# Moving the residual update of a row group ahead of the next group's convolution in a macaron block with a state space layer

**Profile.** One profiled execution on the slowest core, in us unless ns is written; L12 is line 12 of the kernel. 1 busy time (PEld: TensorE's weight loads), 2 busy tenths in 40 slices (PEclk: granted clock), 3 DMA queues, 4 the chain that ended last, 5 costly groups with the idle time before them and its releaser, 6 DMA issues.

```text
span 688.5 us, 11429 instructions
## 1 busy us (share of the span) xinstructions
PE 632.9 (92%) x3756; PEld 530.4 (77%) x3756; DVE 511.7 (74%) x1430; ACT 319.6 (46%) x577; POOL 306.8 (45%) x240
## 2 busy tenths in 40 slices
PE   0998899999997998999999999986988999999997
PEld 0777788988986976677686776845877889889887
DVE  3999877779896439687786877869799586586652
ACT  3653523524534436665466655653554435335322
POOL 1488674556624444333433344340153643644542
PEclk9999999999998999999999999999999999999999
DMA  9200200000000000000000000000000000000000
GB/s 337 90 2 1 69 2 1 1 1 1 1 0 1 1 1 0 1 1 2 0 0 0 0 0 0 0 1 0 1 1 1 0 31 0 30 0 0 30 1 31
DMA packets 6968, 11.12 MB, mean 16 GB/s; under 512 B 1040, under 2 KB 5904, under 8 KB 6544
## 3 DMA queue, kind: packets, MB, share of 16 engines
q1 hardware_dynamic: 6928, 10.63, 4.4%
HBM read 8.53 MB, written 2.10 MB: 15 GB/s over the span
## 4 chain that ended last, share of the span: by engine, by line
PE 59%; DVE 27%; issue 8%; ACT 2%; POOL 1%; SPq 1%; DVEq 0%; POOLq 0%; ACTq 0%
PE bank L1440 38%; PE bank L1585 16%; DVE work L813 5%; PE bank L1446 4%; DVE x L885 2%; DVE work L492 1%; DVE equal L586 1%; DVE work L610 1%; DVE work L855 1%; DVE equal L594 1%; DVE workr L720 1%; DVE work L598 1%; DVE work L588 1%; DVE equal L583 1%; DVE stats L503 1%
## 5 line engine op out<-in xcount | busy, mean ns | idle before, releaser
L1300 POOL TENSOR_TENSOR workr<-work,workr 128x512 fp32r<-128x512 f32 x64 | 102.3, 1599 | 163.4 <-ACT workr L995 163.3
L1585 PEld LDWEIGHTS bank<-wd,workr 128*128 128x128 f32 x768 | 102.6, 195 | 5.0
L1585 PE MATMUL bank<-wd,workr 128*128 128x256 f32 x768 | 104.6, 287 | 0.0
L1440 PE MATMUL bank<-workr,wg 128*128 128x512 f32 (+1 forms) x384 | 101.0, 398 | 1.1 <-DVE work L610 0.8
L1440 PE MATMUL bank<-workr,wu 128*128 128x512 f32 (+1 forms) x384 | 98.3, 391 | 0.0
L995 ACT ACTIVATE workr<-work 128x512 fp32r<-128x512 f32 x64 | 40.4, 630 | 105.1 <-PE bank L1585 61.5
L1446 PE MATMUL bank<-cst,work 128*128 128x128 f32 (+1 forms) x368 | 57.6, 281 | 32.2 <-DVE work L492 18.4
L1440 PEld LDWEIGHTS bank<-workr,wu 128*128 128x128 f32 x384 | 72.8, 190 | 15.6
L610 DVE SCALAR_TENSOR_TENSOR work<-work,bank 128x512 f32<-128x512 f32 x64 | 43.7, 683 | 52.0 <-PE bank L1440 23.1
L1446 PEld LDWEIGHTS bank<-cst,work 128*128 128x128 f32 (+1 forms) x368 | 43.2, 146 | 47.9 <-issue 30.6
L1440 PEld LDWEIGHTS bank<-workr,wg 128*128 128x128 f32 x384 | 69.1, 191 | 13.3 <-DVE work L610 1.2
(11 more groups left out here) (151 smaller groups left out, 1145.8 us busy)
## 6 DMA issues: line engine op xcount, KB each, us to landing
x<-in_u SPq DMA_DIRECT2D x4, 512.0 KB, 6.6
out<-x SPq DMA_DIRECT2D x3, 512.0 KB, 3.0
work<-in_wg SPq DMA_DIRECT2D x1, 1024.0 KB, 5.6
staged<-in_wu SPq DMA_DIRECT2D x1, 1024.0 KB, 7.7
staged<-in_wd SPq DMA_DIRECT2D x1, 1024.0 KB, 12.5
work<-in_win SPq DMA_DIRECT2D x1, 640.0 KB, 3.6
work<-in_de SPq DMA_DIRECT2D x1, 512.0 KB, 11.0
work<-in_ue SPq DMA_DIRECT2D x1, 512.0 KB, 11.7
```

The costliest lines, as they stand in the source:

```text
L1300: gp.tensor_tensor(gus[:, LO, n % 2, :], gu[:, n % 2, :], gus[:, HI, n % 2, :].bitcast(fp32), ALU.subtract)\
L1440: last = nc.tensor.matmul(out, lhsT, rhs, start=n == 0, stop=n == len(pairs) - 1)
L1585: last = nc.tensor.matmul(o, lhsT, rhs, start=u % NU == 0 and m == 0 and g % 2 == 0, stop=u == NU - 1 and m == 2, skip_group_check=True)
```

**Starting point.**

| quantity | value |
|---|---|
| time, median of 3 | 690.45 us |
| time of the profiled execution | 690.26 us |
| its span | 688.5 us |
| PE busy | 632.9 us, 92% |
| DVE busy | 511.7 us, 74% |
| ACT busy | 319.6 us, 46% |
| POOL busy | 306.8 us, 45% |
| chain that ended last, by engine | PE 59%, DVE 27%, issue 8%, ACT 2% |

**Reference program.**

```python
zxbcdt = u @ W_in.T                       # u = layernorm(x)
z, xBC, dt = ...                          # 512 | 640 | 8 columns
for k in range(4): conv = conv + conv_w[:, k] * xpad[:, k:k + L, :]
xBC = silu(conv)
dt = softplus(dt + dt_bias)
y = ssd_scan(x * dt[..., None], A * dt, B_ssm, C_ssm, block_len=64) + D_param[:, None] * x
y = rmsnorm_grouped(y * silu(z), norm_w)  # y * rsqrt(mean(y*y) + eps) * norm_w
return y @ W_out.T                        # added to the rows x
```

**Patch.** It touches the queue of VectorE alone. All steps of `norm` that are left after `state_of(k)` now run in a row there, ahead of `scan_in(k + 1)`; right after that comes `residual(b - 1)` with its sums, ahead of the convolution of p=0. The calls of `norm` in and after that convolution go, and so do the two steps of `sizes` in `residual`; `chains` makes two steps of `sizes`.

```diff
                 def chains():
-                    for _ in range(2):
-                        sizes()
-                        norm()
+                    sizes()
+                    sizes()
...
-                norm()
+                while norm.n < norm.count:
+                    norm()
                 scan_in(k + 1)
+                if prev:
+                    ch.wait(norm.last)
+                    residual(b - 1)
                 if front:
                     conv(f, r, 0, chains)
                 weights_of(k + 1, 1)
-                norm()
                 gated(k, q, 0)
-                norm()
-                while norm.n < norm.count:
-                    chains()
-                if prev:
-                    ch.wait(norm.last)
-                    residual(b - 1, sizes)
                 sizes()
                 from_before(k + 1, b, q, 1)
```

**Predicted.** VectorE was taken as the bound, barely, in a group's first part. Six full groups gaining 0.9 us each, 5.4 us, less 1.5 us in the first group, gave 4 us: 686.5 us, range 683 to 691.5.

**Effect.** The edit cost 1.5% of the run time.

The changed kernel takes 701.13 us, the median of four runs (699.3 to 703.68), against 689.91 us before in the same comparison: a ratio of 1.0148, with a 95% interval of 1.011 to 1.0186. It is slower by some 10 us by the ratio, 11.2 us by the medians. The profiled execution took 703.68 us, the slowest of its four, and its span is 701.9 us; so the 13.4 us between this span and the 688.5 us of the kernel before are more than the change costs in most executions. Run again beside the experiments, the kernel before has medians of 691.61 and 692.28 us, so kernels are best set side by side by their ratios to it. The helpers' lines are four lower than before: L1436 and L1442 are the matmuls and transposes that were L1440 and L1446, L1145 is `conv_in` and L1152 the SiLU.

What follows compares the result with a forecast made beforehand.

Steps and rivals of the forecast that it cites:

- The first group costs 1.5 us: First group: fourteen steps of the other chain stand in a row ahead of the scan, a loss of 1.5 us.
- Eight root steps: VectorE's idle gap of 1.71 us before L830: eight steps left, at an estimated 0.18 us each, 1.4 us, fit.
- The residual needs 1.9 us in front of the convolution: VectorE's 1.22 us gap: convolution starts about 0.7 us late, recovers without root steps between taps; gated product keeps its time.
- 1.26 us for the first update: Residual on VectorE: forecast assumed the usual 0.48 us for its first update; keeping 1.26 us would delay the convolution 1.5 us.
- TensorE gives back 0.95 us in each full group: TensorE's only idle time in a group, ended by the last SiLU; 0.9 us counted in each of six full groups.
- The strongest way to end slower: First update keeps 1.26 us, convolution 1.5 us late, TensorE stalls some 0.8 us per group: 695 us; slower had chance 0.1.

**Why the prediction was wrong.**

The forecast was 686.5 us within 683 to 691.5, slower by over 0.5% with a chance of 0.1; measured were 701.13 us. The measured outcome has two causes, the first somewhat the larger. One is the chain of 15 small steps that now stands in a row ahead of the mask product (`scan_in`) in the first group: with that group alone back in its old order the kernel takes 696.02 in place of 701.13 us (1.0059 in place of 1.0148 times before), and this row of steps made alone in the kernel before takes that to 1.0067 times its time. The other is the residual in its new place, where GpSimd's products slow it down: with the first group in its old order, the kernel takes 691.48 us with the residual in its old place (1.0008 times before) and 696.02 us with it in the new one.

- *The first group costs 1.5 us.* This step failed by most: the two traces put 7.3 us there (51.61 for 44.34). The 1.5 us came without a working; fourteen steps at some 0.20 us each, as they took, are 2.8 us of VectorE's time alone. And VectorE's time was not the price: the mask product behind them came 3.05 us later, ScalarE's queue stood still behind the copy that needs it, and TensorE behind ScalarE, 5.28 us in place of 1.90. That wait then cost again as much: TensorE went on at half its clock for some 8 us. With unused products that kept TensorE busy through the stall, the clock stayed at 1.00, and the 12.09 us from TensorE's restart to the next step sizes became 8.35.
- *Eight root steps (the small steps towards the RMS factor) fit the 1.71 us gap of a full group.* Right: with this chain alone moved in seven groups the kernel took 691.48 us, 1.0008 times before. It also had to be ahead of the mask product; with the steps of the changed kernel just behind it in all groups, a full group took 32.9 us and the kernel 721.37 us.
- *The residual needs 1.9 us in front of the convolution, so the convolution is 0.7 us late and makes that good, and the gated product behind it comes when it did.* Failed. The two updates took 2.59 us and not 0.9, and the convolution began 3.4 us after they did. It began 11.2 us behind TensorE's first transposes of the group in the kernel before (421.85 to 433.09) and 13.3 us behind them in the changed one (402.28 to 415.62), so it was 2.1 us late, and only 0.5 us of that was made good. From the same transposes to the end of the gated product (`gated`) it was 16.5 us before (421.85 to 438.3) and 18.1 us after (402.28 to 420.3). The row of the kernel before with 1.26 us for the first update, at 409.37 us, was read as a peculiarity that might stay behind; it was the sign of GpSimd running beside it, from 408.93 to 410.35 us, and GpSimd's timeline would have shown two more products in the new place, just behind the mask product, at 431.78 and 432.90 us. With the first group in its old order and GpSimd made to wait until the residual was done, both updates finished in 0.87 us, and the kernel took 688.75 us in place of 696.02.
- *TensorE gives back 0.95 us in each full group.* Mis-sized, even with both costs taken away. In the kernel in which GpSimd waits, the full groups took 28.6 us each for 29.0 before, 0.4 and not 0.9 us less (28.3 for 28.9 in the last four of the six): 0.7 us of TensorE's wait for the last SiLU stay. That kernel was at 0.9963 times before, so the idea behind the change holds, with a smaller gain.
- *The strongest way to end slower* had the second mechanism right: late convolution, late gated product, a stall of TensorE by 0.8 us; measured were 1.10 us. It was given too little weight. Its sum doesn't come out either: six times 0.8 us and the first group's 1.5 us on top of 690.45 are 696.8 us, not 695. And a full group lost 0.5 us and not 0.8, in part because TensorE's wait at the end of the group shrank by 0.25 us at the same time.

The rest of the traces' difference is 1.7 us in the last group and 1.6 us behind it. In the changed kernel's last group the chain meets GpSimd's products and the mask product is late for ScalarE by 2.50 us:

```profile
469.95 0.89 DVE L446 TENSOR_TENSOR rs<-rs 128x2 f32<-128x2 f32 x1
...
471.07 0.90 DVE L442 TENSOR_SCALAR varc<-rs 128x2 f32<-128x2 f32 x1
471.88 0.28 DVE L830 TENSOR_TENSOR work<-bank,cst 128x128 f32<-128x128 f32 x1
```

The kernel with only the chain moved (first group in its old order, residual in its old place) has such a wait too, of 2.90 us, and a last group of 33.1 us at full clock, against 32.9 before; so the wait alone is cheap. The changed kernel with TensorE kept busy in the first group has the changed kernel's last group, and took 33.8 us there at full clock; in the changed kernel's own trace, with 34.6 us, the clock averaged 0.87 and 0.79 in two stretches of 5 us, from 464.4 to 474.4 us. So about half of the 1.7 us goes with the clock. Behind the last residual the clock was 1.00 for 10 us in the two traces whose last group has the old order (the kernel before and the one with only the first group changed), and the rest took 211.3 and 211.2 us. In all six traces whose last group has the chain in a row it fell there, to averages between 0.66 and 0.83 over the 10 us, and the rest took 211.7 to 212.9 us. Open is what in the last group's new order brings that fall about; no run takes the new order out of the last group alone.

**What to carry to other kernels.**

Before a chain of small steps is put into an idle gap, ask what stands right behind it in the queue and which in-order queue waits for that: here the price was not the chain's own time but that of the longest queue that stopped, and when TensorE stopped for 5.28 us, its clock fell too. Read the timeline of every engine in the stretch that work moves into, GpSimd's above all when the work reads two operands from SBUF; a row whose first instance takes 1.26 us and whose second takes 0.48 is telling of a neighbour. And look at the first and last trips of a pipeline by themselves: the same edit filled a gap in the middle groups and cost about half of the loss or more in the one group without that gap.

**What the hardware showed that was not expected.**

- An instruction on two numbers per partition takes 0.15 to 0.17 us alone and 0.89 or 0.90 us beside a GpSimd product; two updates of 128x256 take 0.87 us and 2.59 us. They seem to wait for GpSimd's instruction to end rather than to run at part speed: in the changed kernel's last group GpSimd worked from 469.77 to 470.83 and from 470.90 to 471.94 us, and the two long steps ended at 470.84 and 471.97 us. A tap of the convolution, with one operand in PSUM, kept its 0.48 us beside the same products (433.09 us before, GpSimd from 432.90 to 433.94). By the Trainium skill, SBUF — State Buffer, section Who interferes with whom, an instruction of VectorE with two SBUF inputs contends with one of GpSimd that reads SBUF, and one with a single SBUF input does not outside the modes that use two ports; the traces agree for the updates and the taps. The long step at 471.07 us has a single SBUF input; whether it ran in such a mode no run here shows.
- The same idle time of 1.9 us of TensorE in the first group was followed by a full clock in the kernel before and in the one with the residual in its old place (44.34 us for the group in both), and by a clock at or near 0.50 for some 6 us in the two others that have the same order in that group (46.53 us, and 46.54 with GpSimd waiting). That moves the time of one group by 2.2 us with no change in it. Why one execution loses the clock there and another does not, no run shows.
